# Attention outputs of a tile in two halves, with a group's output projection between them, in a six-layer local-attention kernel

## The chip, the cores and the metric

The kernel runs on one core of one Trainium2 chip. The metric is the device time of one execution in microseconds (us); with several executions the median stands for the kernel. PE is TensorE, DVE is VectorE, ACT is ScalarE, POOL is GpSimd and SP is SyncE.

## The reference, cut to what matters

The input is x of shape (2, 1024, 128), fp32, that is 2048 tokens of width 128. The program computes a first attention over the 16 heads of one token, then a block of six layers, then a layer norm and a residual. Nearly all time is in the six layers, and the change is there:

```python
for i in range(6):
    x = attn_layer(shift_tokens(x), Wqkv[i], q_scale[i], k_scale[i], Wo[i]) + x
    x = ffn_layer(shift_tokens(x), ln_g[i], ln_b[i], W1[i], b1[i], W2[i], b2[i]) + x

def attn_layer(x, Wqkv, qs, ksc, Wo):              # 16 heads of 64, windows of 32 tokens
    q, k, v = jnp.split(x @ Wqkv, 3, -1)
    q = l2norm(q) * qs; k = l2norm(k) * ksc        # and rotary tables on both
    sim = einsum('bhwie,bhwje->bhwij', q, look(k)) * 8.0   # own window and the one before
    attn = softmax(where(mask, -max, sim), -1)
    out = einsum('bhwij,bhwje->bhwie', attn, look(v))
    return out.reshape(b, n, 1024) @ Wo            # 1024 -> 128
```

The feed-forward layer is a layer norm, a projection to 2 x 341, a gated gelu and a projection back to 128.

## The kernel before, in words

**Tiles and groups.** The 2048 tokens of a layer are 16 tiles of 128 tokens; six layers make 96 tiles, numbered through. Four tiles form a group of 512 tokens, 24 groups in all. Work on a tile is cut into units, and every unit is one run of matmuls into one slot of a ring of four PSUM slots, each two banks wide (`ring`, `RING = 4`). The units of tile n are q, k and v (projections, L941 and L949), qT and kT (transposes, L955), S (scores: 8 mask matmuls at L962, then 64 small fp32 matmuls at L970), PT (transposed probabilities, L978) and O (attention outputs, 64 small fp32 matmuls at L988). The units of group g are W (output projection, eight fp32 matmuls of 512 columns, L995), mean and var (L999, L1002), h0 to h2 (L1006, L1007) and y (L1011). The trace shows an fp32 matmul as two passes: W has 16 records, O has 128, S has 8 + 128; a transpose has one. Each record of a matmul has one of a weight load beside it.

**The order on TensorE.** TensorE takes the units in the order `ORDER`, which `pe_order` makes before the program is built. At step i every kind in the tuple `STEP` is placed once, for the tile i - LATE[kind], or for a group if that is due in this step (every fourth step). So step i holds q and k of tile i, PT and O of tile i - 3, and qT, kT, v and S of tile i - 1. W of group g stands in step 4g + 7, the step of O of tile 4g + 4; mean and var follow one step later, h two steps later, y three. A step with a W is called a W step below; a step number 47 has W of group 10 and O of tile 44.

**Slots.** `assign_slots` deals the slots when the program is built: a unit takes the slot that is said to come free first (a count of units, `HOLD`, is the estimate). TensorE waits for `drained[s]` before a unit writes a slot that another held. A unit's last matmul raises `filled[kind]`; the engine that reads the slot raises `drained[s]`. ACT empties PT, qT, kT, v and O into SBUF (L710, L739, L743), DVE reads q and k (L826, L829), scores (L844, L849), W (L863), mean (L872), the feed-forward halves (L887) and y (L893).

**What O and W wait for.** O waits for PT of its tile to be in SBUF (ACT, L710), for v, and for the copies of v that SP's queue builds (`windows`, L982). W of a group waits until O of the group's last tile is in SBUF (L991), which was O of the step before. ACT holds O of the next group's first tile until `filled["W"]` has come (L763), since W reads `oT`. DVE adds W to the residual at L863.

The lines of TensorE's part that matter:

```python
elif kind == "O":
    for part in ("PT", "v"):
        pe.wait_ge(*read(part, n))
    pe.wait_ge(*windows(n))
    for ch in range(0, NC, 2):
```

Of the kernel before, what the change touches and what calls it, by code (L numbers as in the profile page):

```python
# [34 lines left out]
NC = INNER // P  # L35
# [4 lines left out]
WPT = P // WIN  # L40
# [473 lines left out]
LT = NT  # L514
TILES = DEPTH * LT
GROUPS = DEPTH * NG
RING = 4
LATE = {"q": 0, "k": 0, "v": 1, "qT": 1, "kT": 1, "S": 1, "PT": 3, "O": 3, "W": 7, "mean": 8, "var": 8, "h": 9, "y": 10}
STEP = ("q", "PT", "k", "qT", "W", "O", "kT", "mean", "y", "v", "var", "S", "h")
LAST = TILES + LATE["y"] + 1  # L520
SS_SCALE = float(2 ** 20)


def tile_at(i, kind):
# [21 lines left out]
ORDER = pe_order()  # L546
# [3 lines left out]
def assign_slots():  # L550


    free, used, where = [0] * RING, [0] * RING, {}
    for k, (kind, n) in enumerate(ORDER):
        s = min(range(RING), key=lambda r: (free[r], r))
        where[kind, n] = (s, used[s])
        free[s], used[s] = k + 1 + HOLD.get(kind, 1), used[s] + 1
    return where


WHERE = assign_slots()
# [3 lines left out]
def layers(nc, c, wt):  # L565
# [4 lines left out]
    with ExitStack() as ctx:  # L570
# [7 lines left out]
        qT, kT = sb("qT", [P, NC, P]), sb("kT", [P, NC, 2, WIN + P])  # L578
# [40 lines left out]
        with nc.Block() as block:  # L619
# [299 lines left out]
            @block.tensor  # L919
            def _(pe):  # L920
                def window(n, j, r):

                    half = slice(64 * r, 64 * r + 64)
                    if j % 2 == 0:
                        return vw[half, n % 2, j // 2, :, :]
                    return v[half, n % 2, r, :, :] if j == 1 + 2 * r else vw[half, n % 2, 2, :, :]

                for kind, n in ORDER:
                    s, uses = WHERE[kind, n]
                    if uses:  # L930
                        pe.wait_ge(drained[s], uses)
                    ps = unit(kind, n)
                    if kind in ("q", "k"):
                        x, layer, t = "qk".index(kind), n // LT, n % LT
                        if kind == "q" and layer and t % TPG == 0:
                            pe.wait_ge(xsA_ready, (layer - 1) * NG + t // TPG + 1)
                        if t == 0:
                            pe.wait_ge(wt.qk_loaded[layer % 2], (layer // 2 + 1) * wt.QK)
                        for h in range(2):
                            f = x * INNER + h * GT  # L940
                            m = nc.tensor.matmul(ps[:, h * GT:(h + 1) * GT], c.xsA[:, tile_col(n):tile_col(n) + P],  # L941
                                                 wt.qkv[:, layer % 2, f:f + GT], start=True, stop=True)
                    elif kind == "v":
                        layer = n // LT
                        if n % LT == 0:
                            pe.wait_ge(wt.v_loaded[layer % 2], (layer // 2 + 1) * wt.V)
                        wv = wt.qkv[:, layer % 2, 2 * INNER:].rearrange("p (c r d) -> p r c d", r=2, c=NC)
                        for r in range(2):
                            m = nc.tensor.matmul(ps[:, r * GT:(r + 1) * GT], c.xsA[:, tile_col(n):tile_col(n) + P], wv[:, r, :, :],  # L949
                                                 start=True, stop=True)  # L950
                    elif kind in ("qT", "kT"):
                        x = "qk".index(kind[0])
                        pe.wait_ge(unit_ready[x], n + 1)
                        for ch in range(NC):
                            m = nc.tensor.transpose(ps[:, ch * P:(ch + 1) * P], rot[:, x, n % 2, ch * P:(ch + 1) * P], c.ident[:])  # L955
                    elif kind == "S":
                        first_tile = int(n % QT == 0)
                        for j in range(WPT):
# [8 lines left out]
                        for ch in range(NC):  # L967
                            for r in range(2):
                                for j in range(WPT):
                                    m = nc.tensor.matmul(  # L970
                                        ps[32 * j:32 * j + 32, r * GT + ch * 64:r * GT + ch * 64 + 64],
                                        qT[64 * r:64 * r + 64, ch, 32 * j:32 * j + 32],
                                        kT[64 * r:64 * r + 64, ch, n % 2, 32 * j:32 * j + 64],
                                        start=False, stop=(ch == NC - 1), skip_group_check=True)
                    elif kind == "PT":
                        pe.wait_ge(pn_ready, n + 1)
                        for ch in range(NC):
                            m = nc.tensor.transpose(ps[:, ch * P:(ch + 1) * P], prob[:, n % 2, ch, :, :].rearrange("p r k -> p (r k)"), c.ident[:])  # L978
                    elif kind == "O":
                        for part in ("PT", "v"):  # L980
                            pe.wait_ge(*read(part, n))
                        pe.wait_ge(*windows(n))  # L982
                        for ch in range(0, NC, 2):
                            for j in range(WPT):
                                for a in range(2):
                                    for r in range(2):
                                        col = r * GT + ch * 64 + 32 * j
                                        m = nc.tensor.matmul(ps[64 * a:64 * a + 64, col:col + 32], window(n, j, r)[:, ch + a, :],  # L988
                                                             pT[64 * r:64 * r + 64, ch + a, 32 * j:32 * j + 32], start=True, stop=True)
                    elif kind == "W":  # L990
                        pe.wait_ge(*read("O", n * TPG + TPG - 1))  # L991
                        if n % NG == 0:
                            pe.wait_ge(wt.wo_loaded, (n // NG + 1) * wt.WO)
                        for ch in range(NC):
                            m = nc.tensor.matmul(ps[:, 0:GT], wt.wo[:, ch, :], oT[:, ch, :], start=(ch == 0), stop=(ch == NC - 1))  # L995
                    elif kind == "mean":
                        pe.wait_ge(xsF_ready, n + 1)
                        col = xcol((n % NG) * GT)
                        m = nc.tensor.matmul(ps[:, 0:GT], c.ones_d[:], c.xsF[:, col:col + GT], start=True, stop=True)  # L999
                    elif kind == "var":  # L1000
                        pe.wait_ge(fsq_ready, n + 1)
                        m = nc.tensor.matmul(ps[:, 0:GT], c.ones_d[:], sd[:], start=True, stop=True)  # L1002
                    elif kind[0] == "h":
                        off, sz = FCH[int(kind[1])]
                        pe.wait_ge(xn_ready, n + 1)
                        nc.tensor.matmul(ps[0:sz, 0:GT], wt.w1[:, F + off:F + off + sz], xn[:], start=True, stop=True)  # L1006
                        m = nc.tensor.matmul(ps[0:sz, GT:], wt.w1[:, off:off + sz], xn[:], start=True, stop=True)  # L1007
                    elif kind == "y":
                        for ch, (off, sz) in enumerate(FCH):
                            pe.wait_ge(*read(f"h{ch}", n))  # L1010
                            m = nc.tensor.matmul(ps[:, 0:GT], wt.w2[0:sz, ch, :], hh[0:sz, ch, :],  # L1011
                                                 start=(ch == 0), stop=(ch == len(FCH) - 1))
                    m.then_inc(filled[kind], 1)


def finish(nc, c, out):
# [149 lines left out]
```

## Time and profile before

| | us |
|---|---|
| median of 3 executions | 1825.06 |
| lowest and highest | 1824.37 and 1834.4 |
| the profiled execution, its own time | 1833.4 |
| its span, first to last instruction | 1831.6 |
| around the span | 1.8 |
| granted TensorE clock, mean over the span | 0.967 of full speed |

The profile is of one execution, which took 8.3 us longer than the median of the three. A row of a timeline has the start, the duration, the engine, the line and the operation, what it writes and reads, the shape and how many records were joined in the row; in brackets stands idle time of the engine before it, and what ended it. Several passes overlap on TensorE, so the duration of a row is longer than the distance to the next start; costs are read as distances of starts. A wait named "issue" is one that no semaphore of the profile ended.

### The profile page before, as it was taken

Reading aid. Unit: us, or ns where it says so; the run is one execution under the profiler, and the core shown is the slowest. Engines: PE = TensorE matmul, PEld = TensorE weight load, DVE = VectorE, ACT = ScalarE, POOL = GpSimd, SP = SyncE. Lnnn points to the kernel's source line nnn. Section 1 sums busy time; section 2 is a strip of 40 time slices with the busy share of each in tenths; the row PEclk is TensorE's granted clock in tenths of the full one; section 3 lists DMA queues with packets and bytes.
Section 4 is the critical chain, followed back from the end, with each engine's and each line's share of the span. In section 5 each row is a group of like instructions: output and inputs, shape, how many; then the busy total and the mean of one; then the engine's idle time right before and its main releaser. Section 6 shows DMA issues by size and latency. Waiting matters only on the chain. (4 is left out here: it accounts for less than half of the span.)

```text
span 1831.6 us, 67475 instructions
## 1 busy us (share of the span) xinstructions
PE 1689.8 (92%) x30124; PEld 1045.9 (57%) x30124; DVE 1377.3 (75%) x1486; ACT 1041.1 (57%) x1357; POOL 1134.5 (62%) x578
## 2 busy tenths in 40 slices
PE   6774899999999998999999999999999999999986
PEld 4551465656555665666656565565656665666552
DVE  2972897787777877778868778778787887887832
ACT  2223565567556556556657656566756765665643
POOL 4763987565656666567656667656675665665611
PEclk9996899999999999999999999999999999999988
DMA  5000122122222112221213222213221221221210
GB/s 149 1 1 0 38 71 54 37 54 85 66 54 54 48 44 89 65 52 50 55 49 88 65 56 54 54 37 90 66 65 37 55 54 48 65 70 40 54 37 23
DMA packets 75892, 99.55 MB, mean 54 GB/s; under 512 B 22486, under 2 KB 35540, under 8 KB 75476
## 3 DMA queue, kind: packets, MB, share of 16 engines
q1 hardware_dynamic: 74916, 94.91, 19.0%
q8 instruction: 238, 3.90, 0.9%
q14 instruction: 50, 0.41, 0.1%
q10 hardware_dynamic: 688, 0.33, 0.1%
HBM read 18.64 MB, written 1.05 MB: 11 GB/s over the span
## 5 line engine op out<-in xcount | busy, mean ns | idle before, releaser
L674 POOL TENSOR_TENSOR rot<-rot 128x1024 f32<-128x1024 f32 x192 | 453.1, 2371 | 279.9 <-DVE rot L829 279.8
L680 POOL TENSOR_TENSOR rot<-rot,rsqrt 128x1024 f32<-128x1024 f32 x192 | 363.8, 1916 | 262.1 <-ACT rsqrt L725 262.1
L941 PE MATMUL ring<-w_qkv,xsA 128*128 128x512 f32 x768 | 373.2, 610 | 4.5 <-PEq L154 4.5
L716 ACT ACTIVATE squares<-ring 128x1024 f32<-128x1024 f32 x192 | 197.1, 1027 | 195.9 <-PE ring L941 195.5
L826 DVE TENSOR_TENSOR rot<-ring,rope_layer 128x1024 f32<-128x1024 f32 x192 | 234.7, 1222 | 90.2 <-ACT squares L716 77.6
L829 DVE TENSOR_TENSOR rot<-ring,rope_layer 128x1024 f32<-128x1024 f32 x192 | 233.0, 1214 | 0.0
L844 DVE TENSOR_REDUCE nmax_l<-ring 128x16 f32<-128x1024 f32 x96 | 117.2, 1220 | 154.0 <-PE ring L970 154.0
L837 DVE TENSOR_REDUCE ss<-squares 128x16 f32<-128x1024 f32 x192 | 220.4, 1189 | 0.2 <-issue 0.2
L955 PE MATMUL ring<-ident,rot 128*128 128x128 f32 x1536 | 208.6, 280 | 12.7 <-POOL rot L680 7.2
L988 PEld LDWEIGHTS ring<-pT,v_win 64*64 64x64 f32 x9216 | 194.2, 138 | 45.1 <-issue 45.1
L988 PE MATMUL ring<-pT,v_win 64*64 64x32 f32 x9216 | 206.2, 223 | 13.2 <-issue 13.2
L955 PEld LDWEIGHTS ring<-ident,rot 128*128 128x128 f32 x1536 | 175.2, 143 | 68.7 <-issue 56.4
L710 ACT ACTIVATE oT_grp<-ring 128x1024 f32<-128x1024 f32 x96 | 98.4, 1026 | 183.7 <-PE ring L988 183.6
L941 PEld LDWEIGHTS ring<-w_qkv,xsA 128*128 128x128 f32 x768 | 134.0, 192 | 120.0 <-issue 113.4
L988 PE MATMUL ring<-pT,v_tok 64*64 64x32 f32 x3072 | 192.9, 222 | 2.5 <-issue 2.5
L685 POOL TENSOR_TENSOR l_prob<-l_prob,rsum 128x1024 f32<-128x1024 f32 x96 | 182.9, 1905 | 12.5 <-DVE rsum L858 12.5
L949 PE MATMUL ring<-w_qkv,xsA 128*128 128x512 f32 x384 | 182.4, 597 | 0.3 <-ACT qT L710 0.3
L970 PE MATMUL ring<-kT,qT 64*32 64x64 f32 x12288 | 145.1, 224 | 31.8 <-issue 31.8
L995 PE MATMUL ring<-oT_grp,w_o 128*128 128x512 f32 x384 | 168.8, 592 | 0.0
L988 PEld LDWEIGHTS ring<-pT,v_tok 64*64 64x64 f32 x3072 | 164.3, 138 | 2.1 <-issue 2.1
L970 PEld LDWEIGHTS ring<-kT,qT 64*32 64x32 f32 x12288 | 140.4, 105 | 40.1 <-issue 35.1
L710 ACT ACTIVATE v_tok<-ring 128x1024 f32<-128x1024 f32 x96 | 98.0, 1021 | 91.8 <-PE ring L949 91.5
(122 smaller groups left out, 2429.5 us busy)
## 6 DMA issues: line engine op xcount, KB each, us to landing
v_win<-v_tok SPq DMA_DIRECT2D x384, 128.0 KB, 2.4
v_win<-v_tok SPq DMA_DIRECT2D x384, 64.0 KB, 2.1
w_qkv<-in_L_ffn_Wqkv SPq DMA_DIRECT2D x18, 512.0 KB, 6.5
w_o<-in_L_ffn_Wo SPq DMA_DIRECT2D x24, 128.0 KB, 3.4
w<-in_L_ffn_W SPq DMA_DIRECT2D x6, 341.0 KB
xin<-in_L_attn_x SPq DMA_DIRECT2D x4, 256.0 KB, 4.6
rope<-in_rope SPq DMA_DIRECT2D x1, 1024.0 KB, 7.1
out<-e_rows SPq DMA_DIRECT2D x4, 256.0 KB, 2.3
```

Of the source, the lines that this page charges most:

```text
L674: nc.gpsimd.tensor_tensor(rot[:, x, n % 2, :], rot[:, x, n % 2, :], rot2[:, x, :], ALU.add).then_inc(rot_ready[x], 1)
L680: nc.gpsimd.tensor_tensor(hv, hv, yv[:, x * HEADS:(x + 1) * HEADS, None].broadcast_to([P, HEADS, DH]), ALU.mult).then_inc(unit_ready[x], 1)
L685: nc.gpsimd.tensor_tensor(prob[:, n % 2], prob[:, n % 2], rs[:, n % 2, :, :, None].broadcast_to([P, NC, 2, 2 * WIN]), ALU.mult).then_inc(p ...
L710: nc.scalar.activation(out, unit(kind, n) if in_ is None else in_, ACT.Copy).then_inc(drained[slot(kind, n)], 1)
L716: nc.scalar.activation(sqr[:, x, :], unit("qk"[x], n), ACT.Square).then_inc(sq_ready[x], 1)
L826: nc.vector.tensor_tensor(heads(rot[:, x, n % 2, :]), heads(unit(kind, n)), table(0), ALU.mult).then_inc(t1_ready[x], 1)
L829: nc.vector.tensor_tensor(heads(rot2[:, x, :]), heads(unit(kind, n))[:, :, ::-1, :], table(1), ALU.mult).then_inc(drained[slot(kind, n)], 1)
L837: nc.vector.tensor_reduce(ss[:, x * HEADS:(x + 1) * HEADS], sqr[:, x, :].rearrange("p (h d) -> p h d", h=HEADS), AX.X, ALU.add).then_inc(s ...
L941: m = nc.tensor.matmul(ps[:, h * GT:(h + 1) * GT], c.xsA[:, tile_col(n):tile_col(n) + P], wt.qkv[:, layer % 2, f:f + GT], start=True, stop ...
L955: m = nc.tensor.transpose(ps[:, ch * P:(ch + 1) * P], rot[:, x, n % 2, ch * P:(ch + 1) * P], c.ident[:])
L970: m = nc.tensor.matmul(ps[32 * j:32 * j + 32, r * GT + ch * 64:r * GT + ch * 64 + 64], qT[64 * r:64 * r + 64, ch, 32 * j:32 * j + 32], kT[ ...
L988: m = nc.tensor.matmul(ps[64 * a:64 * a + 64, col:col + 32], window(n, j, r)[:, ch + a, :], pT[64 * r:64 * r + 64, ch + a, 32 * j:32 * j + ...
```

## The change: what it does

The kinds O1, S1, v1 and q1 are second halves of O, S, v and q. Only O1 is put in `STEP`, so only O is cut: O does the head pairs ch 0 and 2, O1 does ch 4 and 6, 32 matmuls (64 records) each, into the same slot. The slot is taken at O and counted as held until after O1, and `filled["O"]` is raised by O1 alone. W moves from ahead of O to between O and O1. In the three steps of four without a W, O1 follows O at once. The waits for PT, v and the windows are stated in both halves.

```diff
-STEP = ("q", "PT", "k", "qT", "W", "O", "kT", "mean", "y", "v", "var", "S", "h")
+STEP = ("q", "PT", "k", "qT", "O", "W", "O1", "kT", "mean", "y", "v", "var", "S", "h")
...
+WHOLE = {"S1": "S", "O1": "O", "v1": "v", "q1": "q"}
+SPLIT = [WHOLE[kind] for kind in STEP if kind in WHOLE]
...
     for k, (kind, n) in enumerate(ORDER):
+        if kind in WHOLE:
+            free[where[WHOLE[kind], n][0]] = k + 1 + HOLD.get(WHOLE[kind], 1)
+            continue
         s = min(range(RING), key=lambda r: (free[r], r))
         where[kind, n] = (s, used[s])
-        free[s], used[s] = k + 1 + HOLD.get(kind, 1), used[s] + 1
+        free[s], used[s] = len(ORDER) * 2 if kind in SPLIT else k + 1 + HOLD.get(kind, 1), used[s] + 1
...
+                def part(kind, count):
+                    if kind not in SPLIT and kind not in WHOLE:
+                        return range(count)
+                    return range(count // 2) if kind in SPLIT else range(count // 2, count)
...
-                    if uses:
+                    if uses and kind == whole:
                         pe.wait_ge(drained[s], uses)
...
-                    elif kind == "O":
-                        for part in ("PT", "v"):
-                            pe.wait_ge(*read(part, n))
+                    elif whole == "O":
+                        for source in ("PT", "v"):
+                            pe.wait_ge(*read(source, n))
                         pe.wait_ge(*windows(n))
-                        for ch in range(0, NC, 2):
+                        for ch in part(kind, NC)[::2]:
...
-                    m.then_inc(filled[kind], 1)
+                    if kind not in SPLIT:
+                        m.then_inc(filled[whole], 1)
```

**TensorE, W step 47.** The rows go from k of tile 47 over the transposes of qT to W and the head of O. In the rows `ring<-oT_grp,w_o` is W, `ring<-pT,v_win` and `ring<-pT,v_tok` are O, `ring<-ident,rot` is qT or kT. Before:

```order
L941 MATMUL ring<-w_qkv,xsA 128x512 [waits slot0_drained]
L941 MATMUL ring<-w_qkv,xsA 128x512
L955 MATMUL ring<-ident,rot 128x128 [waits unit_q_ready,slot2_drained]
L955 MATMUL ring<-ident,rot 128x128 x7
L995 MATMUL ring<-oT_grp,w_o 128x512 [waits slot2_drained,slot3_drained]
L995 MATMUL ring<-oT_grp,w_o 128x512 x7
L988 MATMUL ring<-pT,v_win 64x32 [waits slot3_drained,v_windows0_ready,slot1_drained]
L988 MATMUL ring<-pT,v_win 64x32 x3
L988 MATMUL ring<-pT,v_tok 64x32
L988 MATMUL ring<-pT,v_win 64x32
```

With the change, the same place, from the last matmuls of O's first half on:

```order
L1001 MATMUL ring<-pT,v_tok 64x32
L1001 MATMUL ring<-pT,v_win 64x32 x6
L1001 MATMUL ring<-pT,v_tok 64x32
L1001 MATMUL ring<-pT,v_win 64x32
L1001 MATMUL ring<-pT,v_tok 64x32
L1008 MATMUL ring<-oT_grp,w_o 128x512 [waits slot3_drained,slot0_drained]
L1008 MATMUL ring<-oT_grp,w_o 128x512 x7
L1001 MATMUL ring<-pT,v_win 64x32 [waits v_windows0_ready,slot2_drained]
L1001 MATMUL ring<-pT,v_win 64x32 x3
L1001 MATMUL ring<-pT,v_tok 64x32
```

W has moved 32 matmuls back, and its slot is the one that q of tile 47 held (slot0) where it was the one of PT (slot3 before). The second half of O carries waits of its own.

**TensorE, the middle of O of tile 45, a step without W.** `v_win` and `v_tok` are the copies and the values that O reads. Before:

```order
L988 MATMUL ring<-pT,v_tok 64x32
L988 MATMUL ring<-pT,v_win 64x32
L988 MATMUL ring<-pT,v_tok 64x32
L988 MATMUL ring<-pT,v_win 64x32 x4
L988 MATMUL ring<-pT,v_tok 64x32
L988 MATMUL ring<-pT,v_win 64x32
L988 MATMUL ring<-pT,v_tok 64x32
L988 MATMUL ring<-pT,v_win 64x32 x6
```

With the change:

```order
L1001 MATMUL ring<-pT,v_tok 64x32
L1001 MATMUL ring<-pT,v_win 64x32
L1001 MATMUL ring<-pT,v_tok 64x32
L1001 MATMUL ring<-pT,v_win 64x32 [waits v_windows1_ready,slot1_drained,slot3_drained]
L1001 MATMUL ring<-pT,v_win 64x32 x3
L1001 MATMUL ring<-pT,v_tok 64x32
L1001 MATMUL ring<-pT,v_win 64x32
L1001 MATMUL ring<-pT,v_tok 64x32
```

The 33rd matmul of O waits for semaphores that O's first matmul has waited for already. In the program this is one instruction more a tile: a wait of its own, beside the one that the matmul carries.

**TensorE, behind the feed-forward units of group 9.** `ring<-f_xn,w1` is h0 to h2, then `ring<-w_qkv,xsA` is q of tile 46, `ring<-ident,l_prob` is PT. Before:

```order
L1006 MATMUL ring<-f_xn,w1 128x512 [waits f_xn_ready,slot0_drained]
L1007 MATMUL ring<-f_xn,w1 128x512
L1006 MATMUL ring<-f_xn,w1 85x512 [waits f_xn_ready,slot3_drained]
L1007 MATMUL ring<-f_xn,w1 85x512
L941 MATMUL ring<-w_qkv,xsA 128x512 [waits slot1_drained]
L941 MATMUL ring<-w_qkv,xsA 128x512
L978 MATMUL ring<-ident,l_prob 128x128 [waits pnorm_ready,slot2_drained]
L978 MATMUL ring<-ident,l_prob 128x128 x7
```

With the change:

```order
L1019 MATMUL ring<-f_xn,w1 128x512 [waits f_xn_ready,slot1_drained]
L1020 MATMUL ring<-f_xn,w1 128x512
L1019 MATMUL ring<-f_xn,w1 85x512 [waits f_xn_ready,slot2_drained]
L1020 MATMUL ring<-f_xn,w1 85x512
L954 MATMUL ring<-w_qkv,xsA 128x512 [waits slot0_drained]
L954 MATMUL ring<-w_qkv,xsA 128x512
L991 MATMUL ring<-ident,l_prob 128x128 [waits pnorm_ready,slot3_drained]
L991 MATMUL ring<-ident,l_prob 128x128 x7
```

Before, q took the slot of S (slot1) and PT the slot of h0 (slot2). Now q takes the slot of h0 (slot0) and PT the slot of S (slot3).

DVE, ACT, POOL and SP keep their instructions and the order of them.

## Rows read from the trace of the kernel before

**Rows 1.** The page: busy time by engine; the instruction queue.
```profile
PE 1689.8 (92%) x30124; PEld 1045.9 (57%) x30124; DVE 1377.3 (75%) x1486; ACT 1041.1 (57%) x1357; POOL 1134.5 (62%) x578
...
q8 instruction: 238, 3.90, 0.9%
```

**Rows 2.** Waits of PE: who, for what, us in total, times, longest.
```profile
PE ring L970 <- issue: 31.8, 21, 2.4
...
PE ring L988 <- issue: 15.8, 17, 3.0
...
PE ring L955 <- POOL rot L680: 7.2, 2, 6.2
...
PE ring L955 <- DVE l_prob L849: 5.1, 3, 2.1
```

**Rows 3.** Timeline of PE, a W step (43), from qT to S.
```profile
876.29 1.04 PE L955 MATMUL ring<-ident,rot 128*128 128x128 f32 x8
877.16 7.03 PE L995 MATMUL ring<-oT_grp,w_o 128*128 128x512 f32 x16
884.13 0.32 PE L988 MATMUL ring<-pT,v_win 64*64 64x32 f32 x8
...
886.12 1.09 PE L955 MATMUL ring<-ident,rot 128*128 128x128 f32 x8
...
888.87 0.41 PE L962 MATMUL ring<-mask,identb 64*32 64x512 bf16 x8
```

**Rows 4.** Timeline of PE, a step without W (45), and the step's end.
```profile
908.40 1.04 PE L955 MATMUL ring<-ident,rot 128*128 128x128 f32 x8
909.37 0.32 PE L988 MATMUL ring<-pT,v_win 64*64 64x32 f32 x8
...
911.22 0.22 PE L988 MATMUL ring<-pT,v_tok 64*64 64x32 f32 x1
911.37 1.36 PE L955 MATMUL ring<-ident,rot 128*128 128x128 f32 x8
...
923.19 1.88 PE L941 MATMUL ring<-w_qkv,xsA 128*128 128x512 f32 x4
```

**Rows 5.** Timeline of PE, from a gap in O of tile 2 to one in S.
```profile
246.95 0.36 PE L988 MATMUL ring<-pT,v_win 64*64 64x32 f32 x10 [0.79 <-issue]
...
247.32 1.09 PE L955 MATMUL ring<-ident,rot 128*128 128x128 f32 x8
248.25 1.88 PE L949 MATMUL ring<-w_qkv,xsA 128*128 128x512 f32 x4
250.06 0.41 PE L962 MATMUL ring<-mask,identb 64*32 64x512 bf16 x8
250.28 1.10 PE L970 MATMUL ring<-kT,qT 64*32 64x64 f32 x91
253.22 0.63 PE L970 MATMUL ring<-kT,qT 64*32 64x64 f32 x37 [1.84 <-issue]
```

**Rows 6.** Windows: us, PE, PEld, DVE, ACT, POOL busy, PEclk, DMA.
```profile
283.00:286.50 3.50, 1.58 (x120) 1.33 (x105) 0.10 (x1) 1.06 (x3) 2.33 (x2) 1.00 0.22 51
286.60:290.00 3.40, 3.40 (x6) 1.29 (x5) 2.26 (x2) 0.15 (x1) 3.40 (x4) 0.50 0.43 116
```

**Rows 7.** Timelines of ACT and DVE: who empties the slots.
```profile
874.83 1.02 ACT L710 ACTIVATE pT<-ring 128x1024 f32<-128x1024 f32 x1
...
876.10 1.21 DVE L829 TENSOR_TENSOR rot<-ring,rope_layer 128x1024 f32<-128x1024 f32 x1
...
884.23 0.69 DVE L863 TENSOR_TENSOR xT<-ring,xT 128x512 f32<-128x512 f32 x1
...
920.68 0.75 DVE L887 SCALAR_TENSOR_TENSOR hidden<-ring,b,gelu 128x512 f32<-128x512 f32 x1
```

More of the change, by code:

```diff
@@ L517 @@
 RING = 4
-LATE = {"q": 0, "k": 0, "v": 1, "qT": 1, "kT": 1, "S": 1, "PT": 3, "O": 3, "W": 7, "mean": 8, "var": 8, "h": 9, "y": 10}
-STEP = ("q", "PT", "k", "qT", "W", "O", "kT", "mean", "y", "v", "var", "S", "h")
+LATE = {"q": 0, "k": 0, "v": 1, "qT": 1, "kT": 1, "S": 1, "PT": 3, "O": 3, "W": 7, "mean": 8, "var": 8, "h": 9, "y": 10, "S1": 1, "O1": 3, "v1": 1, "q1": 0}
+STEP = ("q", "PT", "k", "qT", "O", "W", "O1", "kT", "mean", "y", "v", "var", "S", "h")
 LAST = TILES + LATE["y"] + 1
 SS_SCALE = float(2 ** 20)
+WHOLE = {"S1": "S", "O1": "O", "v1": "v", "q1": "q"}
+SPLIT = [WHOLE[kind] for kind in STEP if kind in WHOLE]
 def tile_at(i, kind):
@@ L926, in window @@
                     return v[half, n % 2, r, :, :] if j == 1 + 2 * r else vw[half, n % 2, 2, :, :]
+                def part(kind, count):
+                    if kind not in SPLIT and kind not in WHOLE:
+                        return range(count)
+                    return range(count // 2) if kind in SPLIT else range(count // 2, count)
                 for kind, n in ORDER:
-                    s, uses = WHERE[kind, n]
-                    if uses:
+                    whole = WHOLE.get(kind, kind)
+                    s, uses = WHERE[whole, n]
+                    if uses and kind == whole:
                         pe.wait_ge(drained[s], uses)
-                    ps = unit(kind, n)
-                    if kind in ("q", "k"):
-                        x, layer, t = "qk".index(kind), n // LT, n % LT
+                    ps = unit(whole, n)
+                    if kind in ("q", "k", "q1"):
+                        x, layer, t = "qk".index(whole), n // LT, n % LT
                         if kind == "q" and layer and t % TPG == 0:
@@ L938, in _ @@
                             pe.wait_ge(wt.qk_loaded[layer % 2], (layer // 2 + 1) * wt.QK)
-                        for h in range(2):
+                        for h in part(kind, 2):
                             f = x * INNER + h * GT
@@ L942, in _ @@
                                                  wt.qkv[:, layer % 2, f:f + GT], start=True, stop=True)
-                    elif kind == "v":
+                    elif whole == "v":
                         layer = n // LT
@@ L947, in _ @@
                         wv = wt.qkv[:, layer % 2, 2 * INNER:].rearrange("p (c r d) -> p r c d", r=2, c=NC)
-                        for r in range(2):
+                        for r in part(kind, 2):
                             m = nc.tensor.matmul(ps[:, r * GT:(r + 1) * GT], c.xsA[:, tile_col(n):tile_col(n) + P], wv[:, r, :, :],
@@ L955, in _ @@
                             m = nc.tensor.transpose(ps[:, ch * P:(ch + 1) * P], rot[:, x, n % 2, ch * P:(ch + 1) * P], c.ident[:])
-                    elif kind == "S":
+                    elif whole == "S":
                         first_tile = int(n % QT == 0)
-                        for j in range(WPT):
+                        for j in range(WPT if kind == "S" else 0):
                             rows = first_tile if j == 0 else 0
@@ L966, in _ @@
                         pe.wait_ge(*read("kT", n))
-                        for ch in range(NC):
+                        for ch in part(kind, NC):
                             for r in range(2):
```

## The prediction

> **What bounds the kernel now.** I read the page first: PE is busy 92% of the span, the next engine 75% [rows 1]. Then the waits of PE: in the six layers hardly one is for another engine. The two that are seen cost 7.2 and 5.1 us in all, and the largest idle times, 31.8 us in S and 15.8 us in O, are put down to "issue", which no semaphore ended [rows 2]. So TensorE is the path, and a change counts by what it does to TensorE's own stream. Then the timeline. W takes 884.13 - 877.16 = 6.97 us and O 886.12 - 884.13 = 1.99 us in a W step [rows 3]; in a step without W, O takes 911.37 - 909.37 = 2.00 us [rows 4], that is 15.6 ns a record where W has 430. O and S are the dense stretches: 256 instructions, weight loads counted, in 2.0 us.
>
> Last I looked at the idle times called "issue". The instruction queue moved 3.90 MB in 238 packets, 16.4 KB each [rows 1]. PE and PEld have 60,248 records [rows 1], with about 860 waits some 61,100 instructions, 257 a packet. One packet therefore holds 256 instructions. The idle times stand in step with them: one stands before the 113th record of O of tile 2, the next before the 100th record of S of tile 4 (8 masks and 91 records) [rows 5]. Between lie 16 records of O, 8 of kT, 4 of v, 8 masks and 91 of S, 127 records or 254 instructions, and two waits: one packet. I laid all 38 idle times of rows 2 on a count of the program's instructions: 36 stand at a packet's edge, at the same place within 256; the other two (3.5 us) are in the last two O. So these 44.1 us are TensorE waiting for its own instructions. They come where an edge falls late in a dense unit: 21 times in S (38 edges lie at its 100th record or later), 15 times in O (19 edges lie at its 107th record or later; the 4 of them in W steps cost nothing, 14 of the other 15 did).
>
> The Trainium skill ("Runtime: NRT & Kernel Launch", Instruction fetch mechanics) says that the next page of 256 instructions is fetched while the current one runs, and that this is mostly hidden. The block size agrees with the trace; that it is hidden does not hold in O and S here. By that sentence the second term below would be nothing on either side, and the sum 4.9 us.
>
> **The change, part by part.**
>
> Work. Every matmul remains, so the base term is zero. DVE, ACT and POOL have the same instructions.
>
> 1. More switches between kinds of matmul. qT takes 0.87 us before W [rows 3], 0.97 us before O [rows 4]: the switch to O costs 0.10 us. W takes 6.97 us, while its 16 records take 0.43 each, 6.88: the way from W to O costs 0.09. From O's last record to the next unit pass 911.37 - 911.22 = 0.15 us [rows 4], against 0.016 between two records: 0.13. Before, a W step had qT to W (nothing), W to O (0.09) and O to kT (0.13). Now it has qT to O (0.10), O to W (not seen; I take O to kT, 0.13), W to O1 (0.09) and O1 to kT (0.13), so 0.23 more, less the 0.03 that the middle of O lost where records change row group: 0.20. Times 24: **+4.9 us**. All of it is on the path. Bounds: 2.4 us if O to W is free, 8 us if it costs twice what O to kT does.
>
> The Trainium skill ("TensorEngine Tiling (Array Packing)", Key Properties) says that a change of tiling mode drains TensorE. The trace agrees with small prices, the 0.10 and 0.13 us above. It speaks against the change, which cuts a run of one mode by a unit of another.
>
> 2. The instruction edges. One instruction more a tile (the wait in the middle of O) shifts all edges: four tiles had about 2,509 instructions and have four more. I placed the edges of the changed program the same way. S has 34 edges at its 100th record or later, not 38. O has 16 at its 107th or later, 5 of them in W steps, so 11 others against 15 before. By rate: S 21/38 x 34 = 19 waits of 1.51 us (31.8/21), 28 us; O 10 waits of 0.66 (without the single 3.0), 7 us; 35 in sum. By the nearest neighbour (each new edge gets what the nearest one at the same place in the group of four cost) it is 39 + 10 = 49 us. I take the middle, 42, against 44.1: **-2 us**. Bounds 32 and 54, so -12 to +10. What the cut is for, a sparse W between dense halves, meets few of these idle times: none stands in O of a W step, and only 2 of the 21 in S do (1.9 and 1.7 us).
>
> 3. The wait in the middle of O, 96 times. Its semaphores have long risen: PT is in SBUF at 875.85 [rows 7], 1.31 us before O now starts (877.16) and 2.3 us before its half; the windows earlier still. Behind it are queued the rest of O and, in W steps, nothing that is late. Cost: between S's masks and its first score stands such a wait too, and the masks' stretch shows nothing of it (rows 5: 250.06 to 250.28, one mask pass). I take **0**. From above: if each cost what a switch does, 0.1 us, it were 9.6 us. Below nothing it can go only through the edges, which is term 2.
>
> 4. Moved waits for slots. W now takes the slot of q, which DVE leaves at 876.10 + 1.21 = 877.31 [rows 7]; W comes at 877.16 + 1.0 = 878.2, 0.85 us later. q behind the feed-forward units takes the slot of h0, left at 920.68 + 0.75 = 921.43 [rows 7]; q starts at 923.19 [rows 4], a cover of 1.76 us, and 1.12 us in the tightest of 22 groups. Both are covered: **0**. If the cover went, each 0.1 us short costs 2.4 us over 24 groups. W ends 1.1 us later, and DVE adds it not at 884.23 [rows 7] but near 885.3; the next to wait is S at 888.87 [rows 3], so nothing is late. O of the tile ends when it did, so ACT and SP get it at the old time.
>
> Sum: 4.9 - 2 + 0 + 0 = +3 us on the profiled execution's 1833.4 (1831.6 of span and 1.8 around it), so 1836.4. That execution is 8.3 us over the median. I put the same +3 on the median 1825.06: **1828**.
>
> The clock adds noise. After an idle time of 1.9 us in S, PE shows 0.50 for a stretch where it had shown 1.00, 1.2 instead of 2.4 GHz [rows 6]. Some, not all, of the longest idle times are followed by such a stretch; it costs 2 to 4 us, so the number of long edges weighs twice.
>
> **Rivals.**
>
> A. It does what it seems made for: W between the halves gives the instruction queue time, and the idle times go. For it: 5 of O's late edges now have a W in the same unit. Against it: those places cost nothing before, and 72 of 96 tiles have no W between the halves. If all of the 44.1 us went, and 9 us of slow clock with them, the time were 1825 + 5 - 53 = 1777; if half, 1803. A gain of over 1% needs some 23 us of 44 to go.
>
> B. Slower: the wait in the middle of O opens the pipeline. Place: the 33rd matmul of O in every tile. O to the next unit shows 0.13 us, qT to O 0.10. If the stream drains and refills, 0.13 + 0.10 = 0.23 us x 96 = 22 us; with 4.9 and edges at their upper bound (+10) it is 1825 + 37 = 1862. It decides from 0.14 us a tile on (13 + 5 = 18 us, 1%). Against it: the wait is satisfied, and the masks in S.
>
> C. The moved slots bite: q waits for h0's gate. The cover is 1.12 us at the least; were a gate 1.5 us later than before, 24 x 0.4 = 9 us, to 1837. That stays within 1%.
>
> **How the numbers follow.** Within 1% of before, 18 us either way and about what a measurement of this kernel can tell from no change: the forecast with C, 0.83. Over 1% faster is A, 0.06: it needs half of the edge time to go, and my count of edges says otherwise. Over 1% slower is B, 0.11: its price was not seen in the trace. The range: term 1 gives 2 to 8, term 2 -12 to 10, term 3 0 to 10, the clock and the spread of executions (1824 to 1834) some 5 more. The ends do not fall together, so 1815 to 1843.
>
> **What would show it.** Right: the distance from qT to O near 0.97 in all steps, O to W 0.1 to 0.2, 24 times; idle times at "issue" still 30 to 38 in number and 32 to 54 us in sum, at new tiles, with one packet between neighbours; none in the second half of an O of a W step; the distance between the 64th and 65th record of O as before, about 0.04 us. Wrong: PE idle before O1, W or q for a semaphore; O over 2.1 us in steps without W; the sum of idle times at "issue" under 30 us.

## The result, and the profile after

Measured beside each other, the changed kernel takes 1848.2 us (median of 7, 1840.57 to 1850.64) and the kernel before 1828.95 (7, 1824.37 to 1835.26): ratio 1.0095, 95% interval 1.007 to 1.0121, slower by about 17 us. The forecast, 1828 with a range to 1843, missed on the slow side. It stood on 1825.06, the median of three executions; over seven the kernel before takes 1828.95, so some 4 of the 20 us between 1828 and 1848.2 are the base and the rest is the change. The profiled execution took 1848.39 us against 1833.4.

The page of the changed kernel, busy times and the instruction queue, to be held against [rows 1]:

```profile
PE 1694.3 (92%) x30124; PEld 1046.7 (57%) x30124; DVE 1374.8 (74%) x1486; ACT 1040.4 (56%) x1357; POOL 1133.9 (61%) x578
...
q8 instruction: 239, 3.92, 0.9%
```

The same records on every engine, and one packet of instructions more. The waits of PE in the changed kernel (who, for what, us in total, times, longest), to be held against [rows 2]; L983 is S, L1001 is O, L968 the transposes, L1020 the feed-forward:

```profile
PE ring L983 <- issue: 37.6, 24, 2.2
PE ring L1001 <- issue: 19.6, 21, 3.7
...
PE ring L968 <- POOL rot L686: 6.9, 1, 6.9
...
PE ring L968 <- DVE l_prob L855: 3.2, 2, 2.1
...
PE ring L968 <- issue: 1.3, 2, 0.7
...
PE ring L1020 <- issue: 1.1, 1, 1.1
```

The idle times called "issue" are 59.6 us in 48 places, where before they were 47.9 in 39. No semaphore holds W, O1 or q. The timeline of PE in the W step of tile 43, to be held against [rows 3]:

```profile
878.35 1.04 PE L968 MATMUL ring<-ident,rot 128*128 128x128 f32 x8
879.32 0.32 PE L1001 MATMUL ring<-pT,v_win 64*64 64x32 f32 x8
...
880.38 7.13 PE L1008 MATMUL ring<-oT_grp,w_o 128*128 128x512 f32 x16
887.45 0.32 PE L1001 MATMUL ring<-pT,v_win 64*64 64x32 f32 x8
...
888.51 1.10 PE L968 MATMUL ring<-ident,rot 128*128 128x128 f32 x8
```

From qT to kT pass 888.51 - 878.35 = 10.16 us, against 886.12 - 876.29 = 9.83 before [rows 3]. Step by step: qT to the next unit 0.97 (0.87 before W), the first half of O 1.06 and the second 1.06 (together 0.13 more than the 1.99 of a whole O), W 7.07 (6.97). That is 0.33 us a W step, where I had 0.20; by medians over 23 of the 24 groups 7.5 us in all.

In a step without W nothing is changed, the wait in the middle of O included. Timeline of PE of the changed kernel, beside [rows 4]:

```profile
897.28 1.04 PE L968 MATMUL ring<-ident,rot 128*128 128x128 f32 x8
898.25 0.32 PE L1001 MATMUL ring<-pT,v_win 64*64 64x32 f32 x8
...
900.10 0.22 PE L1001 MATMUL ring<-pT,v_tok 64*64 64x32 f32 x1
900.25 1.09 PE L968 MATMUL ring<-ident,rot 128*128 128x128 f32 x8
```

O takes 900.25 - 898.25 = 2.00 us, as before. And the pair of idle times of [rows 5] is there again, one packet apart (O record, kT 8, v 4, masks 8, S 90):

```profile
243.61 0.36 PE L1001 MATMUL ring<-pT,v_win 64*64 64x32 f32 x10 [0.40 <-issue]
...
244.01 1.09 PE L968 MATMUL ring<-ident,rot 128*128 128x128 f32 x8
244.94 1.88 PE L962 MATMUL ring<-w_qkv,xsA 128*128 128x512 f32 x4
246.75 0.41 PE L975 MATMUL ring<-mask,identb 64*32 64x512 bf16 x8
246.98 1.10 PE L983 MATMUL ring<-kT,qT 64*32 64x64 f32 x90
...
249.91 0.64 PE L983 MATMUL ring<-kT,qT 64*32 64x64 f32 x38 [1.84 <-issue]
```

Here the second idle time is followed by slow clock (windows of the changed kernel, columns as in [rows 6]):

```profile
247.00:250.40 3.40, 1.56 (x136) 1.39 (x120) 1.41 (x2) 1.43 (x3) 2.76 (x2) 1.00 0.17 43
250.50:253.90 3.40, 3.40 (x6) 1.39 (x5) 2.45 (x2) 0.00 (x0) 2.31 (x2) 0.50 0.38 104
```

**The account.** I set the units of both programs side by side and gave each its median length. From the first unit of the layers to the last, the trace of the changed kernel is 18.9 us longer. 7.5 are switches. The idle times are 9.3 longer (the 11.7 at "issue", less 2.4 in waits for DVE and POOL). 2.1 are left, for slow clock. The first unit of the layers starts at 178.57 instead of 182.49, which is why the profiled executions are only 15 us apart. What had to be tested was whether the 11.7 us belong to the places of packet edges, and not to the new order.

### The profile page after: what moved, and what is told of

It reads as the page before. It is cut to its first block and busy times, and to the rows that moved or that the text cites. A ratio compares the mean times of both kernels' runs of the same rounds, so it can differ in the third digit from the quotient of the medians.

```text
span 1846.6 us, 67571 instructions
## 1 busy us (share of the span) xinstructions
PE 1694.3 (92%) x30124; PEld 1046.7 (57%) x30124; DVE 1374.8 (74%) x1486; ACT 1040.4 (56%) x1357; POOL 1133.9 (61%) x578
## 5 line engine op out<-in xcount | busy, mean ns | idle before, releaser
L1001 PEld LDWEIGHTS ring<-pT,v_win 64*64 64x64 f32 x9216 | 194.4, 136 | 46.9 <-issue 46.9
L968 PE MATMUL ring<-ident,rot 128*128 128x128 f32 x1536 | 209.8, 281 | 11.6 <-POOL rot L686 6.9
L1001 PE MATMUL ring<-pT,v_win 64*64 64x32 f32 x9216 | 209.8, 221 | 11.1 <-issue 11.0
L968 PEld LDWEIGHTS ring<-ident,rot 128*128 128x128 f32 x1536 | 176.2, 143 | 67.4 <-issue 57.3
L1001 PE MATMUL ring<-pT,v_tok 64*64 64x32 f32 x3072 | 192.6, 220 | 8.6 <-issue 8.6
L983 PE MATMUL ring<-kT,qT 64*32 64x64 f32 x12288 | 146.0, 225 | 37.6 <-issue 37.6
L1001 PEld LDWEIGHTS ring<-pT,v_tok 64*64 64x64 f32 x3072 | 162.8, 136 | 8.5 <-issue 8.5
L983 PEld LDWEIGHTS ring<-kT,qT 64*32 64x32 f32 x12288 | 140.5, 105 | 44.3 <-issue 39.3
```

The source lines that it names most:

```text
L983: m = nc.tensor.matmul(ps[32 * j:32 * j + 32, r * GT + ch * 64:r * GT + ch * 64 + 64], qT[64 * r:64 * r + 64, ch, 32 * j:32 * j + 32], kT[ ...
```

## The experiments

Each ratio is against runs of the kernel before on the same chip. "Idle" is the sum of PE's waits for "issue" in the layers, of the profiled execution. "Switches" is read from medians of the units. A place in S counts its 8 masks too, as in the prediction.

**1. The wait alone.** O in two halves, but W stays in front; against the changed kernel:

```diff
-STEP = (..., "qT", "O", "W", "O1", "kT", ...)
+STEP = (..., "qT", "W", "O", "O1", "kT", ...)
```

> The two halves of O stand next to each other behind W, as O did before; only the one wait instruction a tile is added. Edge theory (TensorE waits for its own instruction packets, 256 instructions each, and the added instruction moves the packet edges): no switch cost, qT 0.87 us before W, W 6.96, O 2.00; waits called issue in S and O about 52 to 58 us in sum against 47.6 before; time over before by 8 to 13 us. Rival, the move of W is what costs (switches of kind and W between dense halves): no difference from before, within 3 us.

Measured: 1841.86 us (1838.1 to 1847.73), ratio 1.0059, interval 1.0036 to 1.0081. Waits of PE in this kernel:

```profile
PE ring L983 <- issue: 36.4, 23, 2.4
PE ring L1001 <- issue: 22.4, 23, 3.4
```

With the rest, idle 62.1 us, 14.2 more than before, with the order of before and every unit as long as before. The one thing that is new is one met wait a tile. It costs nothing where it stands; as an instruction it moves all edges behind it. The idle time came out above the 52 to 58 that I expected, the time as expected. In the trace the layers are only 6.8 us longer than before, since it has less half clock and 2.8 us less in waits for DVE and POOL.

**2. The order alone.** The changed kernel, O1 without waits of its own, so that it has as many instructions as before:

```diff
-                        for source in ("PT", "v"):
-                            pe.wait_ge(*read(source, n))
-                        pe.wait_ge(*windows(n))
+                        if kind == "O":
+                            for source in ("PT", "v"):
+                                pe.wait_ge(*read(source, n))
+                            pe.wait_ge(*windows(n))
```

> The change with W between the halves, but the second half states no waits, so a tile has as many instructions as before. Edge theory: the edges are back at the places of before, waits called issue 44 to 50 us; what is left is the switches, +0.34 us in each of 24 W steps, so 8 us over before. Rival, the move of W is the whole cost: as slow as the change, 17 to 20 us over before.

Measured: 1848.2 us (1844.63 to 1853.62), ratio 1.0095, interval 1.0073 to 1.0117; the 8 us that I expected would have been 1.0044, and lie outside. The trace: switches 7.5, idle 53.1 us, 5.2 more than before, and its layers are 13.5 us longer. I laid its edges beside those of the kernel before: 220 of 235 stand at the same record. The other 15 are the ones that the new order moved, all in O or W of a W step, and none of them costs anything in either kernel. The same 220 places cost 44.5 us before and 49.6 here. The most regular of the new costs stands at the 101st to 103rd record of O in the fourth tile of a group (tiles 27, 47, 67, 87): nothing before, 0.6 to 2.2 us here. So equal counts did give equal places, but equal places don't mean equal costs, and I had counted on that; why they differ is open. The rival named beforehand, that the move of W is the whole cost, gave 17 to 20 us, and by the time alone it can't be told from this result. Against it speak the trace, where the units in W steps are 7.5 us longer and no more, and e1_halves_stay, which loses 11 us with W in its old place.

**3 and 4. Edges held in place.** Four tiles are 2508 instructions in the kernel before, so edges drift through the units. About 52 further waits behind each W, for a unit drained long ago, make them 2560, ten packets, and each edge then keeps its place in every group. Against the kernel before:

```diff
+PADS = [72, 53, 50, 52, 52, 52, 50, ..., 13, 0]
...
                     m.then_inc(filled[kind], 1)
+                    if kind == "W":
+                        for _ in range(2 * PADS[n]):
+                            pe.wait_ge(*read("O", n * TPG + TPG - 1))
```

Two written waits make one instruction. The fourth kernel differs in its first numbers only ([100, 100, 100, 75, 52, ...]), which puts the edges elsewhere.

> The kernel before, with some 52 waits that are satisfied put behind each W, so that four tiles have 2560 instructions, ten packets, and the packet edges stand at the same ten places of every group; places chosen where the traces of before and of the change show little idle time. 1,168 instructions more. Edge theory: waits called issue 15 to 27 us in sum instead of 47.6, time 15 to 28 us under before. Rival (idle times come with the rate of instructions, wherever the edges are): same or slower, up to 3 us slower for the added instructions.

> The same padding with the edges at the ten worst places. Edge theory: three to four idle times a group, waits called issue 75 to 105 us in sum, time 35 to 65 us over before. Rival: as e3, no difference between the two paddings beyond 3 us.

Measured: e3_pad_good 1855.31 us (1845.0 to 1857.0), ratio 1.0118 (1.0089 to 1.0146); e4_pad_bad 1907.16 (1903.96 to 1913.87), ratio 1.0417 (1.039 to 1.0444). Waits of PE of e4_pad_bad:

```profile
PE ring L971 <- issue: 61.0, 39, 2.5
PE ring L989 <- issue: 37.4, 33, 4.0
```

Idle is 110.1 us with those of other lines. Some 12 of it are not edges: the first three groups had 100 waits behind W, and O then started 3.8 to 4.0 us late. The "bad" places cost more than expected (75 to 105 us idle, 35 to 65 us of time). The "good" ones failed: one of them, at the 111th record of S in each group's first tile, had only been guessed from neighbours and stood idle for 1.8 to 2.1 us in most groups. Idle was 47.1 us, no less than before, and 16 stretches of half clock lie wholly in its layers, against 10 before. Two rows of its timeline show the price:

```profile
1590.87 0.44 PE L971 MATMUL ring<-kT,qT 64*32 64x64 f32 x26 [2.08 <-issue]
...
1592.85 1.91 PE L1008 MATMUL ring<-f_xn,w 128*128 128x512 f32 x2
...
1595.62 1.02 PE L1008 MATMUL ring<-f_xn,w 128*128 128x512 f32 x2
```

Behind an idle time of 2.08 us a pair of matmuls takes 1.91 us that takes 1.02 three microseconds later.

**5 and 6. Better places, waits behind k.** With the idle times of six traces by place, I chose again, and put the waits behind k of each group's second tile, in the kernel before and in the changed one:

```diff
+                    if kind == "k" and n % TPG == 1 and n > 1:
+                        for _ in range(2 * PADS[n // TPG]):
+                            pe.wait_ge(*read("k", n - TPG))
```

> The kernel before, with about 52 further waits on TensorE behind k of every fourth tile (waits for units drained tiles ago, so they are met at once). They bring the TensorE stream from 2508 to 2560 instructions for four tiles, ten packets of 256, so that a packet's edge stands at the same place of every group, and the place was chosen from the six traces so far: it puts no edge into the last third of an S unit or the second half of an O unit except one that showed no idle time in any run. Edge theory: the idle time at edges falls from 44.5 us in 37 stalls to about 6 in 2 to 10 stalls, and the half-clock stretches in the layers go with it except those at the seams between layers; the time falls by 30 to 50 us, to 1780 to 1800 us. Rival (the idle time follows the number of instructions or of waits, or moves to the next dense unit whatever the edge's place): 1829 to 1850 us. Rival (waits cost time on the path, some 30 ns each, 1200 of them): 1830 to 1865 us, with idle time before qT.

> The changed kernel with the same treatment: about 48 met waits behind k of every fourth tile, edges held at the corresponding places (no stall to be expected at an edge). It has the change's switches between transposes, 64x64 and 128-wide matmuls and no edges. If the change costs its switches (0.33 us for each of the 24 groups by the traces) and the rest of its loss is edges, it stands 7 to 9 us behind e5_hold_before and both have about 6 us of idle time at edges. If the change costs something else as well (a wait of DVE or ACT that the edges hid), the distance is 12 us or more; if it pays once the edges are gone, as it was meant to, the distance is under 4 us or below nothing.

Measured: e5_hold_before 1877.82 us (1865.71 to 1883.42), ratio 1.0251 (1.0222 to 1.0281); e6_hold_after 1848.63 (1841.43 to 1851.59), ratio 1.0089 (1.0065 to 1.0113). Waits of PE of e5_hold_before; L956 is qT, L989 O, L971 S:

```profile
PE ring L956 <- issue: 54.8, 23, 10.1
...
PE ring L942 <- issue: 16.8, 22, 1.4
...
PE ring L989 <- issue: 4.4, 3, 2.3
PE ring L971 <- issue: 2.4, 2, 1.7
```

The dense units are nearly free of idle time, 6.8 us where it was 47.6. But the edges are not: the 16.8 us at L942 are 22 edges at the first or second record of q, right behind an S, 0.35 to 1.4 us each. All edges together cost 23.2 us where I expected about 6, so an edge just behind a dense unit costs as well. And the second rival was right as well: 52 waits behind k are in the open. Timeline of PE of e5_hold_before:

```profile
1336.20 1.88 PE L942 MATMUL ring<-w_qkv,xsA 128*128 128x512 f32 x4
1340.04 1.14 PE L956 MATMUL ring<-ident,rot 128*128 128x128 f32 x8 [1.97 <-issue]
```

and its windows at that place, columns as in [rows 6]:

```profile
1340.00:1340.80 0.80, 0.76 (x7) 0.79 (x8) 0.80 (x2) 0.00 (x0) 0.80 (x1) 1.00 0.30 87
1341.00:1347.00 6.00, 6.00 (x139) 5.61 (x138) 4.20 (x5) 3.25 (x4) 4.72 (x3) 0.50 0.01 3
```

52 waits leave 1.97 us idle and 111 waits, in the second group, 10.11: (10.11 - 1.97) / 59 = 0.14 us each, beyond some 38 that are hidden. Slow clock follows here too. So these two kernels can't be compared with each other for the change: e6 has four waits fewer a group in the open, 57.3 us of idle against 80.2, and less slow clock. That e6 stands 29 us ahead was not what I expected.

**7. W behind an uncut O.** Against the kernel before:

```diff
-STEP = (..., "qT", "W", "O", "kT", ...)
+STEP = (..., "qT", "O", "W", "kT", ...)
```

> The kernel before with W moved behind the whole of O, O not cut: one less change of kind than in the change (qT O W kT against qT O W O1 kT), no instruction more. By the traces the switches would be qT to O +0.09 us over qT to W and O to W +0.07 us, and none for W to O: +0.16 us for each of 24 groups, +4 us. Packet edges: the same count of instructions, with 64 earlier O instructions in each group, idle time within 5 us of that before. Expected 1829 to 1838 us, likeliest 1833. If the cut of O itself costs more than the further switch (its two halves drained by DVE and ACT apart), this kernel shows less than 2 us over before.

Measured: 1834.01 us (1828.49 to 1844.75), ratio 1.0026 (1.0007 to 1.0045). A W step in its timeline:

```profile
871.96 1.04 PE L955 MATMUL ring<-ident,rot 128*128 128x128 f32 x8
872.93 0.32 PE L988 MATMUL ring<-pT,v_win 64*64 64x32 f32 x8
...
875.30 7.13 PE L995 MATMUL ring<-oT_grp,w_o 128*128 128x512 f32 x16
882.27 0.93 PE L955 MATMUL ring<-ident,rot 128*128 128x128 f32 x7
```

(O here holds a small idle time at an edge, hence 2.37.) qT to O is 0.10 longer and W 0.01, but kT behind W is 0.06 shorter than behind O, and a whole O in front of W takes the usual 2.00: 0.05 us a group, 1 us in all, against my 0.16. Of the change's 0.33 us a group 0.05 are thus W's new place, and 0.28 the cut, of which 0.13 are in the two halves and 0.10 in W before the second half.

**8 and 9. The waits spread over covered places.** 12 behind W (10 in every fourth group, 45 to 50 in the first six), 12 (8 in the changed kernel) behind k of the group's first tile, 28 behind the h units. The edit is the one of the kernel before; the changed one has 8 for the 12:

```diff
+                    more = PADS[n] if kind == "W" else 0
+                    more = 12 if kind == "k" and n % TPG == 0 and n else more
+                    more = 28 if kind == "h2" else more
+                    for _ in range(2 * more):
+                        pe.wait_ge(*read("k", n - TPG if kind == "k" else n * TPG))
```

with PADS = [50, 50, 50, 50, 50, 45, 10, 12, 12, 12, 10, ..., 0, 0] in both.

> The kernel before, its stream again brought to ten packets of 256 for four tiles, but with the met waits spread over three places that have long work queued on the engine ahead of them: 12 behind W (6.96 us long; 52 stood there in e3_pad_good without idle time behind them), 12 behind k of the group's first tile (52 there were 2 us too many in e5_hold_before, which leaves room for about 35), 28 behind the h units. Edges stand, from the seventh group on, where the eight traces had stalls of 0.7 us a group in all (q and S of one tile), while the first six groups drift there with 50 waits behind each W. Edge theory with hidden waits: some 25 to 30 us at edges against 44.5 before, hence 1805 to 1820 us. If the waits behind h or k are in the open (as behind k in e5): 5 us or more of idle time before mean, q or qT, and 1825 to 1850 us. If edges do not decide: 1830 us with as much idle time as before in other places.

> The changed kernel with the same treatment (12 waits behind W, 8 behind k, 28 behind h; edges held at the corresponding places). Its switches cost 7.5 to 8 us by the traces. If switches and edges are all that the change costs, it stands 6 to 10 us behind e8_spread_before, within 3 us of each other in idle time at edges; e6_hold_after stood 29 us ahead of e5_hold_before, which the theory puts down to the waits behind k alone (there O behind qT sets in later in the changed kernel's groups) and not to a gain by the change. If the change in itself is a gain that edges hid, it is level with or ahead of e8_spread_before.

Measured: e8_spread_before 1798.58 us (1789.95 to 1806.14), ratio 0.9847 (0.9805 to 0.9888); e9_spread_after 1812.46 (1806.66 to 1820.85), ratio 0.9912 (0.988 to 0.9943). Waits of PE of e8_spread_before:

```profile
PE ring L971 <- issue: 9.2, 6, 1.9
...
PE ring L989 <- issue: 6.6, 6, 2.3
```

and of e9_spread_after:

```profile
PE ring L984 <- issue: 18.5, 12, 2.1
...
PE ring L1002 <- issue: 8.7, 8, 2.3
```

With the small ones idle is 20.8 and 31.3 us. e8_spread_before does the work of the kernel before with some 1400 instructions more and is 28 us faster, and only 3 stretches of half clock lie wholly in its layers, 24 us in sum where they are 61 before. I had expected 1805 to 1820. It beats both kernels. The changed kernel, so treated, is 14 us behind it: 7.5 for switches, and 10.5 more idle, part of it at the 122nd record of S in each group's third tile. That place is the same in both kernels; it stood idle in 6 of 17 groups here and in two in e8_spread_before. I had expected 6 to 10; nothing speaks for a hidden gain.

**10 and 11. One shift, once.** 24 waits behind the first W alone, in either kernel:

```diff
+                    if kind == "W" and n == 0:
+                        for _ in range(48):
+                            pe.wait_ge(*read("k", 0))
```

> The kernel before with 24 met waits once, behind the first W, where they are hidden: every later packet edge comes 24 instructions earlier in the program, and nothing else changes. Four tiles are 2508 instructions here, 52 under ten packets, so the edges take only five places relative to the units and the same ones again and again; a table of the idle time by place, made of the eight traces so far, gives 57 us at edges for this kernel against 40 for before (44.5 measured). Edge theory: idle time at edges 53 to 65 us in about 50 stalls, time 1838 to 1855 us, likeliest 1845: as slow as the changed kernel, with no change in order. If edges are chance that a single shift doesn't move: 1825 to 1834 us.

> The changed kernel with the same 24 met waits once. Here four tiles are 2512 instructions, 48 under ten packets: 16 places, and the table gives 40 us instead of 47 (56.1 measured, so the table is short by 9 and its 7 us of gain are within its error). Edge theory: 40 to 56 us at edges, time 1832 to 1848 us, likeliest 1841: level with or ahead of e10b_shift_before although its switches cost 7.5 us more. If the change costs its time by the order alone, it stays 1.0% behind before plus whatever e10b_shift_before loses.

Measured: e10b_shift_before 1840.17 us (1832.04 to 1848.95), ratio 1.0043 (1.0019 to 1.0067); e11b_shift_after 1849.73 (1844.28 to 1858.13), ratio 1.0102 (1.0067 to 1.0138). Waits of PE of e10b_shift_before:

```profile
PE ring L970 <- issue: 39.1, 25, 2.4
PE ring L988 <- issue: 16.7, 20, 2.3
```

Idle is 60.9 us, 57.4 of them at edges, as the table of places said (57), and 13.0 more than before. The time rose by 8 us, less than the 15 I took as likeliest. For the changed kernel the shift gained nothing: idle 58.7, time as without it. It stands 10 us behind e10b_shift_before, not level with it, with 2.2 us less idle time and 7.5 more for switches.

**All together**, in us against the kernel before of the same job (time: ratio less 1, by 1830):

| kernel | idle | switches | sum | layers in the trace | time measured, interval |
|---|---|---|---|---|---|
| the change | +11.7 | +7.5 | +19 | +18.9 | +17 (13 to 22) |
| e1_halves_stay | +14.2 | 0 | +14 | +6.8 | +11 (7 to 15) |
| e2_no_wait_between | +5.2 | +7.5 | +13 | +13.5 | +17 (13 to 21) |
| e3_pad_good | -0.8 | 0 | -1 | +16.2 | +22 (16 to 27) |
| e4_pad_bad | +62.2 | 0 | +62 | +71.3 | +76 (71 to 81) |
| e7_w_behind_o | -1.1 | +1 | 0 | -1.7 | +5 (1 to 8) |
| e8_spread_before | -27.1 | 0 | -27 | -43.9 | -28 (-36 to -21) |
| e9_spread_after | -16.6 | +7.5 | -9 | -13.0 | -16 (-22 to -10) |
| e10b_shift_before | +13.0 | 0 | +13 | +9.4 | +8 (3 to 12) |
| e11b_shift_after | +10.8 | +7.5 | +18 | +15.8 | +19 (12 to 25) |

e5_hold_before and e6_hold_after are left out, as their waits stand in the open. Idle and switches give eight of the ten within 7 us. Part of that agreement is chance: idle and layers come from one execution each, the time from the median of several. The profiled execution of e8 took 1789.95 us and was the fastest of its five, and its layers are 17 us shorter than its idle time explains; that of e3 was the fastest of its four (1845.0). Slow clock and the waits of PE for other engines are in no sum. For e3 I took the stretch from q of tile 4 to q of tile 95: it is 23.9 us longer than before, of which units at half clock are 15, waits for DVE and POOL 7, an S unit that is 0.18 us longer in each group 4, and idle time at "issue" 1; all other units are some 4 shorter. The 14 us of e4 are not taken apart.

## Why the prediction was wrong

That TensorE's stream is the path, and that the idle times called "issue" stand at packet edges, both held. 46 of the 48 idle times of the changed kernel, 56.1 of 59.6 us, stand at edges on the count of its instructions. Without a change of order, e4_pad_bad and e8_spread_before moved the time by +76 and -28 us by added met waits; these stand in the open for 12 us in e4, and slow clock moved with the edges in both. The steps, as the prediction numbered them:

- Step 1, switches, +4.9: 7.5 to 8, the upper end of my bounds. qT to O was right (0.10), O to W too (0.13, seen as the two halves' surplus). The failed part is that W to O would cost what it did before, less 0.03 from the middle of O: W in front of a half takes 0.10 us longer than in front of a whole O, and the 0.03 did not come back. 0.33 a group for 0.20.
- Step 2, edges, -2 with bounds -12 to +10: this is the step that failed. It was +11.7: 56.1 us at edges for the 42 that I took, 2 us over my upper bound of 54, and 48 idle times where I had named 30 to 38. I had two estimates, a rate over "late" records (35) and nearest neighbours (49), and took the middle. The first was the worse: whether an edge costs depends on which tile of the group it is in, not on its lateness alone. The 98th record of S in the group's second tile never cost anything in e4_pad_bad, while the 84th in its fourth tile cost 0.9 to 1.7 each time. Averaging over all S units spread a rate where there is a table. The count under the rate was read off wrongly too: the 38 and 34 edges of S lie at its 92nd record or later; at the 100th or later, as I wrote, there are 25 before and 29 with the change, so more of them and not fewer. The neighbours came nearer, and fell short by 7 as well.
- Step 3, the wait in the middle: 0 on the path, as taken, and rival B is out: O in two halves takes 2.00 us. What it costs it costs as an instruction, through step 2 (e1_halves_stay).
- Step 4, slots: right, no wait of PE before W or q for DVE or ACT. DVE now waits for W (33.6 us in 24 waits of the add, 6.2 before), and nobody waits for DVE on that account. Rival C is out.
- The clock: I put it in the range alone. It adds 2 us to the change by the traces, but some 15 us in e3_pad_good.
- Rival A is out: no edge in O of a W step cost anything in either kernel, so W between the halves had nothing to cover. (With W behind the whole O, in e7_w_behind_o, three of them cost 0.4 to 0.7 us.)

What I didn't see is that the kernel before stands at a good place already. Its four tiles are 52 short of ten packets, so its edges visit some five sets of places only, and a shift by 24 instructions makes it 8 us slower with no change in the order. A change that alters the count in each tile exchanges these places for others. By my table of places, an estimate from the idle times of eight traces that is not printed here, single shifts of the kernel before give 38 to 58 us at edges, and it stands at 40 (44.5 measured). By that estimate there was more to lose than to gain; one shift was run. The chance of slower by over 1% was too small at 0.11. The measured ratio of 1.0095 is itself just within 1% by its middle.

Open: why a given place costs 1.9 us in one group and nothing in another (6 of 17 in e9_spread_after), or nothing in one kernel and 2.2 us in another (e2_no_wait_between), and what makes slow clock follow some idle times and not others of equal length.

## What to carry to other kernels

If a TensorE program has units of hundreds of short matmuls, look for idle times called "issue" and count instructions between them: a constant count is a packet, and each instruction added or taken anywhere ahead, even a wait that is met, moves them all. Read a small change of the order against such a shift before believing it, and put the same shift into the old kernel as a control. Where the stream can be brought to whole packets per loop by met waits in places with long work queued on the engine, the edges can be kept out of the dense units: 1.5% here. It takes trials and a trace of each: of three tries in the kernel before, two came out slower (e3_pad_good by 1.2%, e5_hold_before by 2.5%), one for a place chosen wrongly, one for waits in the open.

## What the runs showed of the hardware

- Met waits on TensorE are free behind work that is long, and only so far: 50 to 75 behind W (7 us) left no idle time, 100 left 3.8 to 4.0 us, 52 behind k 1.97; behind k each further one costs 0.14 us.
- An edge in S or O costs between nothing and 3.7 us, by its place. Elsewhere it seldom costs, except close behind a dense unit: in e5_hold_before 22 edges at the start of q, right behind S, cost 16.8 us. The Trainium skill ("Runtime: NRT & Kernel Launch", Instruction fetch mechanics) calls the crossing from one block of instructions to the next mostly hidden; of the 235 crossings in the layers before the change 198 show no idle time, and the other 37 put 44.5 us on the path.
- Splitting the run of 64x64 matmuls in O by W costs 0.28 us beyond setting W behind the whole run. The wait has no part in it: without it (e2_no_wait_between) a W step is as long.
